# Retention in half chunks of 64 tokens, compact states and small TensorE tiles in a two-layer macaron block

### Which function is being tuned?

```python
def _L0_attn_ref(X, W_Q, W_K, W_V, W_G, W_O, gn_weight, gn_bias):
    Q = _xpos(einsum('bse,hed->bhsd', X, W_Q)); K = _xpos(einsum(..., W_K), downscale=True)
    V = einsum('bse,hed->bhsd', X, W_V)
    D = where(n[:, None] >= n[None, :], gam ** (n[:, None] - n[None, :]), 0)
    Y = einsum('bhst,bhtv->bhsv', einsum('bhsd,bhtd->bhst', Q, K) * D, V)
    Yn = groupnorm(Y) * gn_weight + gn_bias          # per head
    return silu(X @ W_G) * Yn @ W_O

def _L1_attn_ref(x, Wq, Wk, Wv, Wg, Wo, gnorm_w):   # rotary q, k; the same decayed sum, in chunks with a state
    o = _chunk_retention(q, k, v, gamma)
    return (rmsnorm(o) * gnorm_w * silu(x @ Wg.T)).reshape(B, T, H * HEAD_V) @ Wo.T

def _L1_ffn_ref(hidden_states, w_router, W1, b1, W2, b2):   # the best half of the tokens, by a router score
    update = sigmoid(top_scores) * (gelu(selected @ W1 + b1) @ W2 + b2)
    return hidden_states + scatter(update)

x = x + 0.5 * _L0_ffn_ref(_layernorm(x)); x = x + _L0_attn_ref(_layernorm(x)); x = x + 0.5 * _L0_ffn_ref(_layernorm(x))
x = x + 0.5 * _L1_ffn_ref(_layernorm(x)); x = x + _L1_attn_ref(_layernorm(x)); x = x + 0.5 * _L1_ffn_ref(_layernorm(x))
```

### Which lines change?

The retention works in eight half chunks of 64 tokens instead of four chunks of 128. Scores, states, carry and attend become matmuls with 64 tokens on one side and 32 or 64 on the other, placed on quarter and half rows and columns of the array; only scores inside a half chunk are computed and masked. The states keep only the columns of each head (32 in phase A, 64 in phase B): the masks `bd0` and `bd1` go, phase A's states are copied by ScalarE with a scale that is 0 or 1 per row, phase B's by a VectorE copy, and GpSimd sums seven states in four additions instead of three in two. The PSUM banks are assigned anew (`AT`, `BT`), and the order of work in the slots of TensorE, ScalarE, VectorE and GpSimd is new.

```diff
+HC = P // 2
+AT = {"score": 0, "ffn1": 3, "xt_p": 6, "qk": 6, "v": 0, "g": 5, "tg": 1, "wo": 1, "xt_c": 7, "ffn2": 2, "xt_r": 5, "up": (0, 1, 5, 2),
...
-            def scores_a(pair):
-                for c in pair:
-                    for g in range(G):
-                        rows = slice(32 * g, 32 * g + 32)
-                        at = bank(g, (c % 2) * 2 * P, 2 * P).rearrange("p (e n) -> p e n", e=2)
-                        mm = nc.tensor.matmul(at, qkt[rows, 1, c * P:(c + 1) * P], qm[rows, :, c * P:(c + 1) * P],
...
+            def scores_a():
+                for c in range(NT):
+                    for e in range(2):
+                        keys, tokens = slice(HC * e, HC * (e + 1)), slice(c * P + HC * e, c * P + HC * (e + 1))
+                        for g in range(G):
+                            rows = slice(32 * g, 32 * g + 32)
+                            at = PS[keys, g * BANK + c * P:g * BANK + (c + 1) * P].rearrange("p (e n) -> p e n", e=2)
+                            mm = nc.tensor.matmul(at, qkt[rows, 1, tokens], qm[rows, :, tokens], start=(c == 0),
...
+            def states_a(sl):
+                for c in range(NT):
+                    for e in range(2):
+                        keys = slice(HC * e, HC * (e + 1))
+                        for g in range(G):
+                            rows = slice(32 * g, 32 * g + 32)
+                            at = (AT["state"] + e) * BANK + ST + c * 2 * E0
+                            mm = nc.tensor.matmul(PS[rows, at:at + 2 * E0].rearrange("p (e n) -> p e n", e=2),
+                                                  qkr[keys, 1, c, rows], pair_of(va[sl.buf(1)], keys, c, g),
...
+            def carry_a(sl):
+                for i in range(1, NH):
+                    c, e = i // 2, i % 2
                     for g in range(G):
...
+                        rows, at = slice(32 * g, 32 * g + 32), (YE + e) * BANK + c * HC
+                        nc.tensor.matmul(PS[rows, at:at + HC], um[rows, i - 1, 0:2 * E0], qkt[rows, 0, i * HC:(i + 1) * HC],
...
+            def attend_a(c, sl):
+                for eh in range(2):
+                    for e in range(2):
+                        keys, at = slice(HC * e, HC * (e + 1)), (YE + e) * BANK + c * HC
+                        for g in range(G):
+                            mm = nc.tensor.matmul(PS[32 * g:32 * g + 32, at:at + HC],
+                                                  va[sl.buf(0)][keys, c, 2 * g + eh, :],
+                                                  sc[keys, ((g * NT + c) * 2 + eh) * HC:((g * NT + c) * 2 + eh + 1) * HC],
...
+                for hd in range(H1):
+                    for e in range(2):
+                        keys = slice(HC * e, HC * (e + 1))
+                        mm = nc.tensor.matmul(y_at(hd, c, e), vv[sl.buf(0)][keys, c, hd * V1:(hd + 1) * V1],
+                                              sc[keys, (hd * NT + c) * HC:(hd * NT + c + 1) * HC], start=False,
...
+            def keep_states_a(count):
...
+                for eh in range(2):
+                    cols = slice(eh * E0, (eh + 1) * E0)
+                    ins = nc.scalar.activation(to[:, :, :, cols], at[:, :, :, cols], ACT.Copy, scale=hm[:, eh:eh + 1])
...
-            def causal_a(c, sl):
-                wait(dve, "sc01" if c < 2 else "sc23", sl.count(0))
...
+            def causal(k, width, sl):
+                wait(dve, "sc", sl.count(0))
+                first = 2 * k
+                at = (BT if width == HC else AT)["score"] + first
+                at = PS[:, at * BANK:(at + 2) * BANK].rearrange("p (g m) -> p g m", g=2)[:, :, 0:NT * width]
...
```

The order of one slot of phase B on TensorE, the new lines alone:

```diff
+                if sl.complete:
+                    transpose_gated(old)
...
+                scores_b()
+                wait(pe, "x1", new)
+                transpose4("ln_ret", x1[sl.buf(1, 4)], BT["xt_p"])
                 if sl.complete:
                     output_b(old)
...
+                wait(pe, "um_sum", now)
+                wait(pe, "msk0", now)
+                wait(pe, "msk1", now)
+                carry_b(0, sl)
+                carry_b(1, sl)
+                rank_first(g, BT["rank"][0])
+                for c in range(NT):
+                    attend_b(c, sl)
+                wait(pe, "ln_ret_xt", new)
...
+                wait(pe, "qm", new)
+                routed_up(3, up[3])
+                wait(pe, "act2", old)
+                states_b(BT["state"], sl)
+                for f in (1, 0, 3, 2):
+                    routed_down(f, BT["mod"], old, 1, 2)
```

More of the change, by code:

```diff
@@ L28 @@
 BK = 96
+HC = P // 2
+NH = S // HC
+ST = HC
 LN_STEPS = ("stats", "mv", "sq", "ve", "rstd", "t", "xt")
-YB, CB, X1, X2 = 4, 5, 6, 7
+YE, YB, CB, X1, X2 = 3, 4, 5, 6, 7
+AT = {"score": 0, "ffn1": 3, "xt_p": 6, "qk": 6, "v": 0, "g": 5, "tg": 1, "wo": 1, "xt_c": 7, "ffn2": 2, "xt_r": 5, "up": (0, 1, 5, 2),
+      "mod": 5, "tqk": 6, "state": 0, "rank": (6, 0)}
+BT = {"score": 1, "xt_p": 0, "qk": 1, "v": 3, "g": 6, "tg": 5, "wo": 6, "xt_r": 5, "up": (0, 0, 1, 3), "mod": 0, "tqk": 2, "state": 1,
+      "rank": (7, 3)}
 class Slot:
@@ L174, in program @@
         names = [f"{st}_{k}" for st in lns for k in LN_STEPS]
-        names += [f"{k}{c}" for k in ("msk", "h", "act") for c in range(4)]
+        names += [f"{k}{c}" for k in ("h", "act") for c in range(4)] + ["msk0", "msk1"]
         names += ["ffn1", "x1", "xb", "x2b", "qk", "v_mm", "g_mm", "prod", "qkr", "v", "tanh", "gate", "tqk", "qm",
-                  "state", "um", "um1", "state_sum", "av0", "av1", "av2", "y", "sq", "var", "gve", "grstd", "yn", "ynw",
+                  "state", "um", "um_pair", "um_two", "um_three", "um_sum", "cy0", "cy1", "y", "sq", "var", "gve", "grstd", "yn", "ynw",
                   "ynb", "gy", "tg", "gt", "wo", "x2", "ffn2", "x3", "nmr", "ln_mod_xn", "rprod", "score", "mod",
-                  "ystore", "base", "sc01", "sc23", "ycopy", "ytok"]
+                  "ystore", "base", "sc", "ycopy", "ytok"]
         names += ["x_in0", "x_in1", "xt_in0", "xt_in1", "out_dve", "weighted", "store", "rot_in",
@@ L279, in scores_b @@
             def scores_b():
                 for c in range(NT):
[L281 to L292, removed]
+                    for e in range(2):
+                        keys, tokens = slice(HC * e, HC * (e + 1)), slice(c * P + HC * e, c * P + HC * (e + 1))
+                        for hd in range(H1):
+                            rows = slice(K1 * hd, K1 * (hd + 1))
+                            at = (BT["score"] + hd) * BANK + c * HC
+                            mm = nc.tensor.matmul(PS[keys, at:at + HC],
+                                                  qkt[rows, 1, tokens], qkt[rows, 0, tokens], start=(c == 0),
+                                                  stop=True, skip_group_check=True)
@@ L301, in states_b @@
[L301 to L332, removed]
+                for c in range(NT):
+                    for e in range(2):
+                        keys = slice(HC * e, HC * (e + 1))
+                        for hd in range(H1):
+                            rows, at = slice(K1 * hd, K1 * (hd + 1)), (k + e) * BANK + ST + c * V1
+                            mm = nc.tensor.matmul(PS[rows, at:at + V1], qkr[keys, 1, c, rows],
+                                                  vv[sl.buf(1)][keys, c, hd * V1:(hd + 1) * V1], start=True, stop=True,
+                                                  skip_group_check=True)
@@ new lines, in states_b @@
+                mm.then_inc(s["state"], 1)
+            def carry_a(sl):
[4 more added lines that the diff above has]
+                        nc.tensor.matmul(PS[rows, at:at + HC], um[rows, i - 1, 0:2 * E0], qkt[rows, 0, i * HC:(i + 1) * HC],
+                                         start=(i <= 2), stop=False, skip_group_check=True)
@@ new lines, in attend_a @@
+            def attend_a(c, sl):
+                for eh in range(2):
+                    for e in range(2):
+                        keys, at = slice(HC * e, HC * (e + 1)), (YE + e) * BANK + c * HC
+                        for g in range(G):
+                            mm = nc.tensor.matmul(PS[32 * g:32 * g + 32, at:at + HC],
+                                                  va[sl.buf(0)][keys, c, 2 * g + eh, :],
+                                                  sc[keys, ((g * NT + c) * 2 + eh) * HC:((g * NT + c) * 2 + eh + 1) * HC],
+                                                  start=False, stop=(eh == 1), skip_group_check=True)
+                if c == NT - 1:
+                    mm.then_inc(s["y"], 1)
@@ new lines, in y_at, with carry_b @@
+            def y_at(hd, c, e):
+                at = (YB + e) * BANK + hd // 2 * 2 * P + c * HC
+                return PS[hd % 2 * V1:(hd % 2 + 1) * V1, at:at + HC]
+            def carry_b(part, sl):
+                if part:
+                    wait(pe, "cy0", sl.k + 1)
+                for c in range(NT):
+                    for hd in range(H1):
+                        e = (hd // 2 + part) % 2
```

(203 more changed lines are left out.)

442 lines of the change are left out of this document (160 added, 282 removed).

### What did one profiled run look like?

How to read it: one execution, slowest core, us unless ns; L and a number is a source line. 1 busy time by engine, 2 the same in 40 slices (tenths; PEclk the granted TensorE clock), 3 DMA queues, 4 the chain that set the end, 5 groups by cost and what they waited for, 6 DMA issues and landing times.

```text
span 874.4 us, 19166 instructions
## 1 busy us (share of the span) xinstructions
PE 785.1 (90%) x7811; PEld 631.9 (72%) x7811; DVE 734.1 (84%) x1912; ACT 409.4 (47%) x806; POOL 428.5 (49%) x299
## 2 busy tenths in 40 slices
PE   4777999999999899989899999999999999999760
PEld 3666877777787777767678877878777887877540
DVE  3788999999999999987778888888778888887666
ACT  1232555455544454553554444555555444555321
POOL 3268777777777877755632333333232232332210
PEclk9996999999999999999999999999999999999785
DMA  6000000000000000010000000000000000000113
GB/s 217 26 25 26 25 17 10 25 25 25 26 25 26 25 25 1 2 49 2 1 1 2 1 2 1 2 2 1 1 1 1 2 1 1 2 1 1 45 53 96
DMA packets 23385, 18.03 MB, mean 21 GB/s; under 512 B 2033, under 2 KB 20610, under 8 KB 23042
## 3 DMA queue, kind: packets, MB, share of 16 engines
q1 hardware_dynamic: 22594, 16.26, 6.1%
q10 hardware_dynamic: 704, 0.54, 0.2%
HBM read 12.61 MB, written 4.19 MB: 19 GB/s over the span
## 4 chain that ended last, share of the span: by engine, by line
DVE 45%; PE 43%; POOL 4%; ACT 4%; issue 3%; DMA 1%; DVEq 0%; ACTq 0%
PE ps L256 8%; PE ps L343 6%; DVE x L1046 6%; DVE sc L1070 6%; PE ps L352 6%; PE ps L567 4%; DVE st_ln_mod L1019 3%; PE ps L251 2%; PE ps L337 2%; DVE st_ln_f L1019 2%; DVE ra L1057 2%; DVE rb L1058 2%; PE ps L559 2%; POOL rstd_ln_f L906 2%; PE ps L267 2%
## 5 line engine op out<-in xcount | busy, mean ns | idle before, releaser
L915 POOL TENSOR_TENSOR grstd<-gve,mhalf 128x32 f32<-128x32 f32 (+1 forms) x32 | 133.9, 4184 | 70.6 <-DVE gve L1107 69.0
L343 PE MATMUL ps<-xt_r,w_s 128*128 128x512 f32 x256 | 131.0, 619 | 1.4 <-ACT xt_r L696 1.4
L352 PEld LDWEIGHTS ps<-w_s,hid 128*128 128x128 f32 x1024 | 121.9, 193 | 9.8 <-issue 8.9
L352 PE MATMUL ps<-w_s,hid 128*128 128x128 f32 x1024 | 125.0, 278 | 0.0
L710 ACT ACTIVATE h<-x,nmr,rstd_ln_mod 128x128 f32<-128x128 f32 x128 | 52.7, 482 | 101.6 <-DVE nmr L1037 101.6
L700 ACT ACTIVATE hid<-ps,b_s 128x512 f32<-128x512 f32 x128 | 88.3, 722 | 14.9 <-PE ps L343 14.6
L906 POOL TENSOR_TENSOR rstd_ln_f<-ve_ln_f,mhalf 128x4 f32<-128x4 f32 x32 | 47.8, 1495 | 81.5 <-DVE ve_ln_f L1032 81.5
L906 POOL TENSOR_TENSOR rstd_ln_mod<-ve_ln_mod,mhalf 128x4 f32<-128x4 f32 x32 | 32.9, 1027 | 99.3 <-DVE ve_ln_mod L1032 99.3
L1070 DVE TENSOR_TENSOR sc<-ps,tri 128x1024 f32<-128x1024 f32 x64 | 75.2, 1217 | 6.6 <-PE ps L275 6.0
L256 PE MATMUL ps<-w_qkvg,xt_p 128*128 128x128 f32 x512 | 68.6, 285 | 0.7 <-ACT xt_p L696 0.7
L256 PEld LDWEIGHTS ps<-w_qkvg,xt_p 128*128 128x128 f32 x512 | 62.9, 198 | 4.4 <-ACT xt_p L696 3.9
(11 more groups left out here) (196 smaller groups left out, 1800.3 us busy)
## 6 DMA issues: line engine op xcount, KB each, us to landing
out_x<-base SPq DMA_DIRECT2D x16, 256.0 KB, 2.4
xin<-in_x SPq DMA_DIRECT2D x15, 256.0 KB, 2.9
xtin<-in_xt SPq DMA_DIRECT2D x15, 256.0 KB, 3.2
rot<-in_rot SPq DMA_DIRECT2D x2, 1024.0 KB, 7.6
w_s<-in_w SPq DMA_DIRECT2D x2, 256.0 KB
xin<-in_x ACTq DMA_DIRECT2D x1, 256.0 KB, 7.3
w_qkvg<-in_wqkvg SPq DMA_DIRECT2D x1, 256.0 KB, 7.5
xtin<-in_xt ACTq DMA_DIRECT2D x1, 256.0 KB, 8.3
```

The lines of the kernel that those rows point to most:

```text
L343: nc.tensor.matmul(bank(k), w1_s[:, f, :], xt["r"][:].rearrange("p j n -> p (j n)"), start=True, stop=True).then_inc(s[f"h{f}"], 1)
L352: mm = nc.tensor.matmul(bank(k, j * P, P), hid[:, f, j * P:(j + 1) * P], w2_s[:, f, :], start=False, stop=(f == NF - 1 and j == NT - 1), s ...
L915: nc.gpsimd.tensor_tensor(grstd[:, 0:n], gve[:, 0:n], mhalf[:, 0:n], ALU.pow) \
```

### What were the times without the change?

| | |
|---|---|
| time, median of 3 runs | 877.86 us (877.29 to 878.77) |
| profiled execution | 876.32 us, span 874.4 us |
| TensorE matmul busy | 785.1 us (90%), 7811 records |
| TensorE weight load busy | 631.9 us (72%) |
| VectorE busy | 734.1 us (84%), 1912 instructions |
| ScalarE busy | 409.4 us (47%) |
| GpSimd busy | 428.5 us (49%) |
| chain that ended last | VectorE 45%, TensorE 43%, GpSimd 4%, ScalarE 4% |
| mean granted TensorE clock | 0.964 of full speed |

### What was expected?

The prediction took TensorE to bound both phases. It summed 16 x (1.0 TensorE phase A + 0.5 VectorE phase A + 1.2 TensorE phase B) = 43 us saved, giving 835 us, range 798 to 890.

### Did it help?

Faster: a run takes 4.2% less time than it did.

The kernel after takes 840.94 us (839.92 to 841.55), 0.9576 of the time before (95% interval 0.9559 to 0.9593); its profiled span is 839.7 us. TensorE's records go from 7811 to 12963, its busy time from 785.1 to 748.2 us, VectorE's from 734.1 to 681.2 us, and GpSimd's rises from 428.5 to 442.1 us.

The account below looks back on a forecast made before the run.

Parts of the forecast that it names:

- TensorE bounds both phases: Retention slots: TensorE, busy 98.9 of 100 us in phase A and 96.7 in phase B, was taken to set the time.
- The prediction's chain pieces for phase A: Phase A retention before: scores 2 x 1.15 us, attend 4 x 0.44, carry 3 x 0.36, used to price TensorE's work.
- VectorE's relief: Masks: over 2.4 us less VectorE work per phase A slot, counted as 0.5 us gained; in phase B nothing.
- TensorE's saving: Retention matmuls on smaller tiles: 1.0 us less per slot in phase A, 1.2 less in phase B.
- a spacing of 14 ns: Retention matmuls after: assumed time per TensorE record, giving 4.4 us per slot in phase A and 3.5 in phase B.
- the prediction's 5.4: Phase A retention before: 5.4 us of TensorE per slot for 126 records, with about 0.3 estimated for six state records.
- the 248 records: Phase B retention after: TensorE records per slot, up from 112, forecast to take 3.5 us instead of 4.7.
- A spacing that never falls below 27 ns: Rival, small matmuls: no faster whatever their size, costing 3.0 us per phase A slot, 2.0 in B; 958 us, chance 0.15.

### Why was the prediction right on the time and wrong on its cause?

The main cause of the gain is that VectorE's masks are half as many, in the new order. With the old tiles in the new order the kernel took 880.8 us; leaving out every second mask there but for one column, with TensorE's matmuls as they were, brought 847.3 us. That is 33 us, of 37 for the whole change (877.9 to 840.9 us). The order alone costs 0.55% (about 5 us), and the small matmuls with the state masks taken off VectorE in phase A bring the last 1.1% (about 9 us). From the other side: with products put back on VectorE in the kernel after, in phase A more than the masks had taken, it took 879.3 us, as long as with the old tiles, so the small matmuls alone do not make the gain. What half the masks would bring in the old order was not run; there the small tiles, which halve them too, were 3.0% slower, and phase B's chain held no mask.

- **"TensorE bounds both phases"** is the step that failed. The prediction read 98.9 of 100 us busy in phase A as TensorE's need. A plain slot of phase A (one without the rounds of the search for the best tokens) took 23.7 us, but with half the masks and the same matmuls, in the new order, it takes 22.8, and then the chain holds TensorE alone: about 0.9 us were waits hidden in a busy row. The chain of plain slots before runs through VectorE, with 23% of it in the masks. In phase B, too, the chain before left TensorE for 5.8 us of a slot of 24.4. The prediction's chain pieces for phase A came from slots with routing rounds, and it read their lengths and not their engines; the page before gave VectorE 45% and TensorE 43% of the chain that ended last, and the prediction passed over it.
- **VectorE's relief was counted at 0.5 us per slot in phase A and nothing in phase B**, 8 us together, since TensorE was to stay full beside it. In the new order, cutting the masks took 1.5 us off the mean slot of phase A (25.23 to 23.70) and 0.7 of phase B (23.99 to 23.33). In phase A the product of output and gate behind them became shorter with them, from 1.33 to 0.68 us. Giving VectorE 3.4 us back per slot of phase A in the kernel after cost 1.9 in the mean of the plain slots (22.3 to 24.2).
- **TensorE's saving was counted at 1.0 us per slot in phase A and 1.2 in phase B**, 35 us together, from a spacing of 14 ns. The spacing was right for phase A, 13.5 ns: the retention's matmuls went from 5.63 to 4.2 us, 1.4 less (the prediction's 5.4 had the state records at 0.3 us, which took 0.67). In phase B the 248 records need 17 ns each, in part since carry runs in two parts that wait, and 4.76 us only became 4.2. Little of it reached the end: beside the masks' relief the small tiles brought 0.7 us per slot in phase A (23.70 to 23.04) and nothing in phase B (23.33 to 23.42). In phase A the small matmuls of attend stood still for 8.0 us in all, with no wait named by the trace; why is open. In phase B half the masks had left TensorE alone on the chain, 23.0 us for a slot, and with the small tiles 4.0 us of the chain run through VectorE, with the slot no shorter. The two terms were wrong in opposite directions and their sum was not, which is luck: 43 us forecast, 37 measured.
- **A spacing that never falls below 27 ns**, the way to 958 us, did not occur: states follow at 11 ns, attend at 12.
- **The order was not priced at all.** The small tiles in the old order made the kernel 3.0% slower, 904.8 us: in phase A a GpSimd queue of group root, state sum and affine took the longest stretch of the chain; in phase B carry, early in the slot, waited for the sum of states made last in the slot before. Moving the sum to VectorE in phase A and the states forward in phase B left it at 905.5 us, since other waits stood right behind. Shown is that the tiles need the new order (840.9 against 904.8 us) and that the order needs the smaller retention (880.8 us without); which of its steps do it is open.
- **What binds now** is TensorE's work: issuing the scores twice put 25 us more into it, by their measured length, and cost 25 us. VectorE is close behind it in phase A, with 1.0 to 1.5 us to spare in a plain slot, and in phase B a part of the chain runs through it. So halving the masks could not have gone much further without the small matmuls: TensorE's need with the old tiles, 22.8 us, would have stopped it.

### What carries over to other kernels?

A busy share near 100% on TensorE does not make it the bound: follow the chain of waits over a typical slot, and if two engines are within a microsecond of each other, price both and take the smaller gain. A change of tile size moves work on every engine that touches the tile, and the elementwise pass over it can be the larger part. Where each engine's order is fixed, price a change together with what waits right behind the longer dependent steps that it brings (here four additions for two); the same tiles made the kernel 4.2% faster in one order and 3.0% slower in the other.

### What did the runs show of the hardware?

Small fp32 matmuls on different quarters and halves of the array follow each other at 11 to 18 ns per record, where none waits for another: 64 records on 64x32 tiles with 32 columns in 0.69 us, 128 with 64 columns in 1.49. With one wait among them, 56 records of phase B's carry took 1.37 us, 24 ns each. The trace's 27 ns before the change (16 records of 128 columns in 0.44 us, on four tiles) was no floor. The Trainium skill, TensorE: Matmul & The Clock Gate, section "Wait — 56ns, not 53.3ns?", states that starts never come closer than about 25 ns. For records on different tiles this trace differs, and the measurement decides.

The product of output and gate in phase A, with two operands from SBUF, lasted 1.54 us before and 0.68 after, for the same shape. Before, it began while a GpSimd product of 1.29 us was under way and ended 0.5 us after that one's end; after, it began between two GpSimd instructions. The Trainium skill, SBUF — State Buffer, section "SBUF: two separate sides", says that a VectorE operation with two SBUF inputs and a GpSimd operation that reads SBUF lock each other out for whole instructions, and this trace agrees. The products put back on VectorE, 1.72 us against 1.22 for masks that read PSUM, may have the same cause; no run separates it.
